# First layer of a two-layer transformer: own buffer for the squares, second norm's transposes one step earlier, key halves of the softmax sums added on GpSimd

### Which function is being tuned?

```python
h = modulate(rmsnorm(x, norm1_w), sh_msa, sc_msa)
q, k, v = split((h @ qkv_w.T).reshape(B, N, 3, H, D))
q = rmsnorm(q, q_norm_w); k = rmsnorm(k, k_norm_w)      # per head of 16
q, k = rotate first 12 of 16 dims of q and k by positions
attn = softmax(einsum('bnhd,bmhd->bhnm', q, k) * 16**-0.5, axis=-1)
o = einsum('bhnm,bmhd->bnhd', attn, v).reshape(B, N, C) @ proj_w.T + proj_b
x = x + g_msa * o
h2 = modulate(rmsnorm(x, norm2_w), sh_mlp, sc_mlp)
x = x + g_mlp * (silu(h2 @ w1.T) * (h2 @ w3.T) @ w2.T)
# second block: layernorm, 16 heads of 64, softmax attention, W_out, gelu MLP of 1024
```

### Which lines change?

- Squares: `sq` gets its own buffer with a part for each token tile, so ScalarE's second square needs neither the first one's sums nor SwiGLU's buffer; it waits for the sums of the pass before.
- Second norm: in the first layer `turned("h2T")` on TensorE and `modulated(... "h2T")` on ScalarE stand in unit 6 in place of unit 7, ahead of `down_first` on TensorE.
- Column sums: GpSimd adds the two key halves of each head's exponentials (`half_sums`, four heads at a time, in units 1, 3, 5 and 7), and TensorE's sum products run over that one half: 8 in place of 16 for each group of eight heads. The eight half sums stand in the memory of the second layer's `W_out`, whose load moves from the start to the end of the first layer's last sums.

```diff
--- before.py
+++ after.py
@@ -119,7 +119,7 @@
         th = sb("th", [P, 512])
         qk1 = sb("qk1", [P, 2, 2, 2, NTOK], F32R)
         t1 = sb("t1", [P, 2, 512])
-        sq = t1[:, 1, :]
+        sq = sb("sq", [P, TT, 512])
         g1 = sb("g1", [P, 2, D])
         g2 = sb("g2", [P, 2, D])
         pg = sb("pg", [P, TT, D])
@@ -186,6 +186,7 @@
         pta_ok, ptd_ok = count("pta_ok", 0, 8), count("ptd_ok", 0, 8)
         av_full, o_ok = count("av_full", 2, 8), count("o_ok", 2, 8)
         pj_full, dn_full, hid_full = count("pj_full", 0, 1), count("dn_full", 0, 1), count("hid_full", 0, 1)
+        ps_ok = count("ps_ok", 4, 0)
         rc_ok, ot_ok = count("rc_ok", 1, 0), count("ot_ok", 1, 0)
         xr_ok, pjg_ok, x2_ok, x2b_ok = count("xr_ok", 1), count("pjg_ok", 1), count("x2_ok", 1), count("x2b_ok", 0, 1)
         tanh_ok, sw_ok, a_ok = count("tanh_ok", 3, 0), count("sw_ok", 3, 0), count("a_ok", 3, 4)
@@ -255,6 +256,10 @@
         def prob(n, hd):
             return pt[:, (HEADS * n + hd) % RING, :]
 
+        def half_sum(hd):
+
+            return wo[1][:, hd % 8, :]
+
         def weight(n, hd):
 
             return pt[:, (8 + (HEADS * (n - NB) + hd) % 6) % RING, :]
@@ -406,11 +411,10 @@
                             hd = 8 * g + 2 * q + hh
                             mm(V[32 * q:32 * q + 32, 0:NTOK], vz[:, n % 2, kt, hd, :], prob(n, hd)[:, kt * NTOK:(kt + 1) * NTOK],
                                start=(hh + kt == 0), stop=(hh + kt == 2))
+                pe.wait_ge(ps_ok.sem, ps_ok.at(n, 2 * g + 2))
                 for hh in range(2):
-                    for kt in range(TT):
-                        for q in range(4):
-                            ins = mm(R[32 * q:32 * q + 32, 0:NTOK], oh0[:, 2 * g + hh, :], prob(n, 8 * g + 2 * q + hh)[:, kt * NTOK:(kt + 1) * NTOK],
-                                     start=(g + hh + kt == 0), stop=(g + hh + kt == 3))
+                    for q in range(4):
+                        ins = mm(R[32 * q:32 * q + 32, 0:NTOK], oh0[:, 2 * g + hh, :], half_sum(8 * g + 2 * q + hh), start=(g + hh == 0), stop=(g + hh == 2))
                 ins.then_inc(av_full.sem, 1)
 
             def weigh_second(n, u):
@@ -571,11 +575,12 @@
                     if u == 6:
                         for m in first(e):
                             maxima_T(m, 0)
+                        for m in first(b):
+                            turned("h2T", m, xn2, xn2_ok)
                         for m in first(d):
                             down_first(m)
                     if u == 7:
                         for m in first(b):
-                            turned("h2T", m, xn2, xn2_ok)
                             hidden(m, 0)
                             hidden(m, 1)
                     if u >= 6:
@@ -619,11 +624,12 @@
                     sp.dma_start(g1[:, :, :], gates[0][0, 0:2 * D].partition_broadcast(P)).then_inc(g1_in.sem, 16)
             sp.wait_ge(mod_ab, 2)
             sp.dma_start(wqkv[1][:, :, :], ins["W_qkv"].rearrange("p (k n) -> p k n", k=FT)).then_inc(wqkv_in[1], 16)
-            sp.dma_start(wo[1][:, :, :], ins["W_out"].rearrange("p (k n) -> p k n", k=KO[1])).then_inc(wo_in[1], 16)
 
             for n in range(1, PASSES + 2):
                 for m in passes(n - 1):
                     if m == NB:
+                        sp.wait_ge(av_full.sem, av_full.at(NB - 1, 2))
+                        sp.dma_start(wo[1][:, :, :], ins["W_out"].rearrange("p (k n) -> p k n", k=KO[1])).then_inc(wo_in[1], 16)
                         sp.wait_ge(a_ok.sem, a_ok.at(NB - 1, 3))
                         sp.dma_start(w1[1], ins["W1"].rearrange("p (k n) -> p k n", k=FT)).then_inc(ffn_in[1], 16)
                     sp.wait_ge(dng_ok.sem, dng_ok.at(m, 0))
@@ -697,6 +703,14 @@
                 i4 = qraw[:, t, :].rearrange("p (q h d) -> p q h d", q=2, d=16)
                 g.tensor_tensor(o4, i4, bcast(cs[:, TT * n + t, 0, :, :], 2, HEADS), ALU.mult).then_inc(m1_ok.sem, 1)
 
+            def half_sums(n, j):
+                pool.wait_ge(ex_ok.sem, ex_ok.at(n, 4 * j + 4))
+                pool.wait_ge(av_full.sem, av_full.at(n, j // 2))
+                for hd in range(4 * j, 4 * j + 4):
+                    x = prob(n, hd)
+                    ins = g.tensor_tensor(half_sum(hd), x[:, 0:NTOK], x[:, NTOK:2 * NTOK], ALU.add)
+                ins.then_inc(ps_ok.sem, 1)
+
             def low_heads(n, t):
 
                 pool.wait_ge(st_ok.sem, st_ok.at(n, t + 1))
@@ -709,6 +723,9 @@
                     if u == 0:
                         for m in first(e):
                             low_heads(m, 1)
+                    if u % 2:
+                        for m in first(n):
+                            half_sums(m, u // 2)
                     if u == 7:
                         for m in first(f):
                             low_heads(m, 0)
@@ -758,9 +775,8 @@
 
             def raw_heads(n, t):
                 bank = filled(act, "qk", n, t)
-                act.wait_ge(hss_ok.sem, hss_ok.at(n, t))
-                act.wait_ge(a_ok.sem, a_ok.at(n - 4, 2))
-                a.activation(sq[:, :], bank[:, :], ACT.Square, scale=0.25).then_inc(sq_ok.sem, 1)
+                act.wait_ge(hss_ok.sem, hss_ok.at(n - 1, t + 1))
+                a.activation(sq[:, t, :], bank[:, :], ACT.Square, scale=0.25).then_inc(sq_ok.sem, 1)
                 act.wait_ge(qf_ok.sem, qf_ok.at(n - 1, t + 1))
                 a.copy(qraw[:, t, :], bank[:, :]).then_inc(qraw_ok.sem, 1)
 
@@ -890,9 +906,10 @@
                     if u == 6:
                         for m in first(e):
                             keep_maxima(m, 0)
+                        for m in first(b):
+                            modulated(m, "h2T", h2, h2_ok, 4)
                     if u == 7:
                         for m in first(b):
-                            modulated(m, "h2T", h2, h2_ok, 4)
                             gate(m, 0)
                     if u == 7:
                         for m in second(b):
@@ -1077,7 +1094,7 @@
             def head_sums(n, t):
                 dve.wait_ge(sq_ok.sem, sq_ok.at(n, t + 1))
                 dve.wait_ge(hr_ok.sem, hr_ok.at(n - 1, t + 1))
-                v.tensor_reduce(hss[:, t, :], sq[:, :].rearrange("p (h d) -> p h d", d=16), AX.X, ALU.add).then_inc(hss_ok.sem, 1)
+                v.tensor_reduce(hss[:, t, :], sq[:, t, :].rearrange("p (h d) -> p h d", d=16), AX.X, ALU.add).then_inc(hss_ok.sem, 1)
 
             def head_norms(n):
```

### What did one profiled run look like?

One profiled execution on the slowest core, in us unless ns is written; L12 is line 12 of the kernel. 1 busy time (PEld: TensorE's weight loads), 2 busy tenths in 40 slices (PEclk: granted clock), 3 DMA queues, 4 the chain that ended last, 5 costly groups with the idle time before them and its releaser, 6 DMA issues.

```text
span 998.5 us, 17349 instructions
## 1 busy us (share of the span) xinstructions
PE 899.0 (90%) x6512; PEld 667.5 (67%) x6512; DVE 592.4 (59%) x1441; ACT 436.6 (44%) x1166; POOL 130.3 (13%) x129
## 2 busy tenths in 40 slices
PE   4737889999898999899899999999999999999896
PEld 1325556767676776576686787787777877877675
DVE  4775786867767642466556466565665665655610
ACT  2215434343344334344345544646556446465421
POOL 1221221211122110010100101001110010010101
PEclk8868889999999999899999999999999999999999
DMA  8140000000000000000001101001000000010100
GB/s 305 63 174 2 12 2 1 17 2 17 17 2 17 1 17 1 16 1 2 16 1 43 64 1 34 1 1 33 1 28 6 1 32 2 1 32 1 32 1 32
DMA packets 12546, 25.74 MB, mean 26 GB/s; under 512 B 2040, under 2 KB 7184, under 8 KB 11952
## 3 DMA queue, kind: packets, MB, share of 16 engines
q1 hardware_dynamic: 12464, 24.63, 7.3%
HBM read 22.46 MB, written 2.16 MB: 25 GB/s over the span
## 4 chain that ended last, share of the span: by engine, by line
PE 77%; DVE 8%; issue 7%; ACT 6%; POOLq 0%; POOL 0%; DVEq 0%
PE T L470 13%; PE T L321 9%; PE V L424 6%; PE T L344 6%; PE R L487 6%; PE R L453 6%; PE T L333 5%; PE T L478 4%; PE T L357 4%; PE T L302 3%; PE V L407 2%; ACT pt L806 2%; PE R L412 2%; PE T L294 2%; PE R L470 2%
## 5 line engine op out<-in xcount | busy, mean ns | idle before, releaser
L470 PE MATMUL T<-h,ffn 128*128 128x256 f32 x576 | 137.5, 393 | 14.9 <-issue 11.6
L470 PEld LDWEIGHTS T<-h,ffn 128*128 128x128 f32 x576 | 111.7, 197 | 33.1 <-issue 16.9
L806 ACT ACTIVATE pt<-T,negb 128x256 f32<-128x256 f32 x256 | 118.1, 477 | 31.0 <-DVE negb L1052 30.9
L321 PE MATMUL T<-h,wqkv 128*128 128x256 f32 x512 | 122.2, 382 | 1.9 <-ACT pt L806 1.9
L1074 DVE TENSOR_TENSOR qk<-T,qk 128x512 fp32r<-128x512 f32 x64 | 44.3, 692 | 128.7 <-ACT qk L773 128.7
L818 ACT COPY osb<-V 128x256 f32<-128x256 f32 x80 | 30.0, 375 | 199.0 <-PE V L424 179.8
L1049 DVE TENSOR_REDUCE negm<-T 128x2 f32<-128x512 f32 x128 | 82.2, 683 | 42.9 <-PE T L333 42.9
L321 PEld LDWEIGHTS T<-h,wqkv 128*128 128x128 f32 x512 | 92.7, 191 | 12.4 <-issue 2.1
L796 ACT ACTIVATE pt<-T 128x512 f32<-128x512 f32 x128 | 66.1, 603 | 74.4 <-PE T L391 74.4
L1043 DVE TENSOR_REDUCE nm<-T 128x2 f32<-128x512 f32 x128 | 79.0, 681 | 29.1 <-PE T L368 24.5
L1061 DVE TENSOR_SCALAR pt<-pt,rinv 128x256 f32<-128x256 f32 x256 | 88.9, 410 | 2.2
(11 more groups left out here) (133 smaller groups left out, 1307.6 us busy)
## 6 DMA issues: line engine op xcount, KB each, us to landing
g<-gates SPq DMA_DIRECT2D x24, 256.0 KB, 3.3
wqkv<-in_W_qkv SPq DMA_DIRECT2D x1, 3072.0 KB, 10.1
X<-in_x SPq DMA_DIRECT2D x8, 256.0 KB, 10.3
ffn<-in_W SPq DMA_DIRECT2D x2, 1024.0 KB, 6.0
out<-X SPq DMA_DIRECT2D x8, 256.0 KB, 2.4
wqkv<-in_adaT SPq DMA_DIRECT2D x2, 768.0 KB, 6.1
wqkv<-in_W_mod SPq DMA_DIRECT2D x2, 768.0 KB, 9.0
wo<-in_W_out SPq DMA_DIRECT2D x1, 1024.0 KB, 12.3
```

The lines of the kernel that those rows point to most:

```text
L321: ins = mm(bank[:, q * NTOK:(q + 1) * NTOK], wqkv[1][:, k, c:c + P], h[:, n % 2, k, :], start=(k == 0), stop=(k == FT - 1))
L470: ins = mm(bank[:, j * NTOK:(j + 1) * NTOK], ws[:, k, c:c + P], h2[:, k, :], start=(k == 0), stop=(k == FT - 1))
L806: ins = a.activation(weight(n, 2 * u + hh)[:, c], bank[:, c], ACT.Exp, bias=negb[:, u % 2, hh, t:t + 1], scale=SCALE[1], accum_out=rsum[:, ...
```

### What were the times without the change?

| | |
|---|---|
| time before, median of 3 runs | 1002.21 us (1000.89 to 1002.72) |
| the profiled execution, its own time | 1000.28 us |
| its span in the profile | 998.5 us |
| TensorE (PE) busy | 899.0 us (90%) |
| VectorE (DVE) busy | 592.4 us (59%) |
| ScalarE (ACT) busy | 436.6 us (44%) |
| GpSimd (POOL) busy | 130.3 us (13%) |
| PE busy in 60 to 100 / 100 to 140 us | 23.10 / 31.94 of 40 us, granted clock 0.71 / 0.84 |
| PE busy in 140 to 380 us, each 40 us | 36.84 to 38.32, granted clock 0.99 to 1.00 |
| PE busy in 380 to 420 us | 33.51 of 40 us, granted clock 0.87 |
| DVE busy in 140 to 340 us, each 40 us | 28.01 to 31.01 |

### Did it help?

The kernel now needs 0.57% less time.

The changed kernel takes 995.41 us, median of 5 runs (994.96 to 999.53), against 1002.21 us for the kernel before in the same rounds: ratio 0.9943, 95% interval 0.9919 to 0.9968. It is faster by 6.8 us, where 25 us were forecast, and outside the range of 967 to 990.

The account below looks back on a forecast made before the run. TensorE was taken to set the first layer's pace, so what leaves its queue leaves the time if the feeder is early enough. 14 + 11 = 25 us off 1002.2 gave 977 us, range 967 to 990.

Parts of the forecast that it names:

- 14 us from halved column-sum products on TensorE: First layer, TensorE: half of 512 column-sum instructions go, 15.3 us, counted as 14 because TensorE is less busy before 140 us.
- 11 us from two waits that end: TensorE's waits for ScalarE's raw q and k copies and before the hidden products: 11 of 19 us counted as kept.
- nothing lost to the 128 sums: GpSimd's 128 sums, about 0.79 us each, 3.2 us per batch of four, add no time to the forecast sum.
- about 9 us of slack for the last batch: GpSimd's last batch can start when the exponentials end at 311.8 and is wanted at 324.0.
- a third batch whose delay to the cosine part: GpSimd's third batch waits for the first group's sum product, delaying the cosine part some 3 us, roughly covered by head norms.
- the rival for a slower kernel: GpSimd's 101 us of sums slow VectorE; head chain and sums late, TensorE idles, clock falls; about 1008 us; slower: chance 0.04.
- 19 us of waits: TensorE's 7.4 us wait for a bank freed by ScalarE's copies, plus 11.6 us of waits before the hidden products.

### Why was the prediction wrong?

Forecast was 977 us: 14 us from halved column-sum products on TensorE, 11 us from two waits that end, and nothing lost to the 128 sums that GpSimd makes instead. Measured was 995.4 us, 6.8 us below the kernel before.

**The main cause: GpSimd's 128 sums cost 31 us, not nothing.** With these sums alone taken out of the changed kernel (TensorE multiplies just the first key half, with as few products as in the changed kernel) it took 964.56 us. The route is short: while GpSimd runs its adds, VectorE's small operations between SBUF buffers last as long as the GpSimd instruction beside them. A step of the head norms on 128x64 values took 0.65 us beside GpSimd's adds and 1.2 us beside its longer multiplications, and 0.23 us when GpSimd was idle. From the column-sum product to the end of the gated residual, VectorE's chain took 13.3 us with the sums and 8.9 without, and TensorE waited 2.73 us for the PSUM bank that this residual frees. The same 75 VectorE instructions of a pass were busy 37.3 us with the sums and 31.8 without, and a steady pass took 46.24 us in place of 41.11. The granted clock had no part in the longer steady pass: two neighbouring passes of the changed kernel, at mean granted clocks of 0.96 and 1.00, took 46.25 and 46.23 us.

**The step that failed** was the cost of the added work. The prediction asked whether the sums, four batches of four in a pass, were early enough: about 9 us of slack for the last batch, and a third batch whose delay to the cosine part "head norms on VectorE roughly cover". Timeliness was right: no wait of TensorE is put down to a sum. But the sum of gains priced VectorE's work as if GpSimd's adds did not touch it, and named the opposite only as the rival for a slower kernel. Of that rival's route, VectorE's slower head chain and TensorE's waits behind it came true; late sums did not, and the mean granted clock in 140 to 300 us was 0.97, far from the 0.71 and 0.84 that it named. Its 1008 us came near to a kernel that it was not made for: with GpSimd's sums and the halved products alone, the kernel before took 1009.25 us. The profile before had the sign already (lines view in 60 to 430 us). In the head norms the first small operation took 1189 ns on average and its two neighbours of the same size 195 ns, and in the timeline the first one ran from 308.86 to 310.05 us, beside GpSimd's cosine part from 308.71 to 309.99:

```profile
L1087 DVE TENSOR_SCALAR hss<-hss 128x64 f32<-128x64 f32 x6 | 7.1, 1189 | 0.2
L1088 DVE TENSOR_SCALAR hr<-hss 128x64 int32<-128x64 int32 x6 | 1.2, 195 | 0.2
L1089 DVE TENSOR_SCALAR hr<-hr 128x64 int32<-128x64 int32 x6 | 1.2, 195 | 0.2
```

In the kernel without GpSimd's sums, whose cosine parts were over by then, the same first operation took 195 ns too.

The Trainium skill, page "SBUF — State Buffer", section "SBUF: two separate sides", states a rule that fits: GpSimd and VectorE share a pair of SBUF ports as an exclusive lock, which whichever starts first holds for a whole instruction, and a VectorE operation with two SBUF inputs or in a two-port mode needs it. The traces agree with it: a step takes 0.23 us beside idle GpSimd and 0.65 us beside an add of about 0.7, it then ends 0.05 to 0.08 us after that add, and VectorE's maxima, which read PSUM, kept 680 ns with the sums and without.

**The 14 us for the halved products** were about right: 12.0 us (976.51 us with whole sums on TensorE, 964.56 us with halved ones and the later load of `W_out`, both without GpSimd's sums).

**The 11 us for the ended waits** were too little: ScalarE's own buffer for the squares and the earlier second norm, with nothing else, took the kernel to 976.51 us, 25.2 us off. The earlier norm alone gives 18 us (983.74 us), own squares 7.2. The prediction cut 19 us of waits to 11 because a shorter queue would meet VectorE sooner; left alone by GpSimd, VectorE kept up. Beside GpSimd's sums the same two parts were worth just 1009.25 - 995.41 = 13.8 us, near the 11. And a wait is worth more than its length where TensorE runs slower behind it: the one of 4.6 us in pass 7 was followed by sixteen products in 6.05 us in place of 3.7, at a mean granted clock of 0.62, and with the earlier norm the stretch around it shrank by 6.3 us.

Taken in this order the terms are 25.2 + 12.0 - 30.9 = 6.3 us. That they meet the measured outcome is no test, since each is the difference of two kernels in one row. In another order they come out otherwise: GpSimd's sums with the halved products lose 7.6 us in the kernel before (1009.25 against 1001.68) and 18.9 us beside the other two parts (995.41 against 976.51).

**Where GpSimd's sums stand matters, but no place tried made them pay.** With its cosine parts put ahead of the third batch of sums the kernel took 984.06 us, 11 us less than the change as it is, as they then run beside VectorE's reads of PSUM. With two batches also held until the head norms are over it took 982.80 us: a head-norm step was back at 226 ns, but the rotation's operations rose from 354 to 647 ns and from 558 to 907 ns. Both stay 6 us or more above the kernel with whole sums on TensorE and none on GpSimd (976.51 us); as shares of the kernel before in the same rounds the three took 0.9845, 0.9823 and 0.9737. Not tried was a place for all four batches beside nothing but VectorE's work on PSUM.

### What carries over to other kernels?

An idle GpSimd isn't free capacity: price each of its SBUF operations by what VectorE does between SBUF buffers meanwhile, and look in the trace before for a small VectorE operation that takes several times what its equals take, beside a GpSimd one. Chains of small dependent operations suffered most here (0.23 to 0.65 us a step, where the larger ones of the rotation grew by 1.6 to 1.8 times), since each step lasted as long as a whole GpSimd instruction; put GpSimd's work beside VectorE's reads of PSUM or leave it on TensorE. A change of several parts should be predicted, and run, part by part: here two parts alone earned 25 us and the third gave back 19 net.

### What was unexpected of the hardware?

The slowdown of a small VectorE operation doesn't go by its own length but by its neighbour's: 0.23 us became 0.65 beside a GpSimd add of about 0.7 us, and 1.2 beside a multiplication of 1.25 us. A step that began 0.02 us ahead of an add kept its 0.20 us. A reduction that reads one SBUF input (`hss`, 680 ns with the sums, 676 without) wasn't slowed beside the same adds.
